# Loads of the experts' weights issued by SyncE at fixed steps instead of by ScalarE in its program

## What was changed

The register load and the two transfers move from ScalarE's program into SyncE's. For the first three tiles the steps stay as they are. For tile u from the fourth on, SyncE issues them three steps after the step of tile u - 3, and first waits until ScalarE has read the bank g of tile u - 3, which ScalarE had by its own order before. Buffers, sizes and all else stay.

```diff
+            def weights(m, u):
+                if u == 0:
+                    due(sp, s_sorted, m, 2)
+                    apart()
+                if u >= WA:
+                    sp.wait_ge(*read(m, f"g{u - WA}"))
+                    apart()
+                e = sp.value_load(expert_of[0:1, parity(m), u:u + 1], min_val=0, max_val=NE - 1)
+                tall = a["w_exp"][bass.ds(e, 1)].rearrange("o p f -> p (o f)")
+                sp.dma_start(w_up[:, u % WA, :], tall[:, 0:2 * F]).then_inc(s_up[u % WA].sem, 16)
+                sp.dma_start(w_down[:, u % WB, :], tall[:, 2 * F:3 * F + MF]).then_inc(s_down[u % WB].sem, 16)
+
             def experts(m, t):
                 if m is None:
                     return
+                for u in range(NU):
+                    if t == (T_W + 2 * u if u < WA else TILE[u - WA] + 3):
+                        weights(m, u)
                 for u in range(NU):
...
-            def weights(m, u):
-                e = act.value_load(expert_of[0:1, parity(m), u:u + 1], min_val=0, max_val=NE - 1)
-                tall = a["w_exp"][bass.ds(e, 1)].rearrange("o p f -> p (o f)")
-                act.dma_start(w_up[:, u % WA, :], tall[:, 0:2 * F]).then_inc(s_up[u % WA].sem, 16)
-                act.dma_start(w_down[:, u % WB, :], tall[:, 2 * F:3 * F + MF]).then_inc(s_down[u % WB].sem, 16)
-
             def tile_up(m, u):
...
                 ins.then_inc(frees(name), 1)
-                if u + WA < NU:
-                    weights(m, u + WA)
...
-                for u in range(WA):
-                    if t == T_W + 2 * u:
-                        if u == 0:
-                            due(act, s_sorted, m, 2)
-                            act.sem_inc(s_sp.sem, 1)
-                        weights(m, u)
```

## The computation

```python
x = x + conv_scan(group_norm(x))        # depthwise 3x3, 256 channels x 16 states, scan over 2304 tokens
t = tokens(x)
t = t + linear_attention(layer_norm(t)) # 8 heads of 16
u = layer_norm(t)
top_logits, top_idx = top_k(u @ Wg, 2)  # 2 of 8 experts for each token
C = sum(one_hot(top_idx) * softmax(top_logits))
h = einsum('bsd,edf->bsef', u, W1)      # F = 384
g = einsum('bsd,edf->bsef', u, W3) + b3
t = t + einsum('bse,bsef,efd->bsd', C, silu(h) * g, W2)
```

## Baseline

| | |
|---|---|
| median of 3 runs | 4248.45 us (4237.47 to 4254.57) |
| the profiled execution, and its span | 4259.8 us, 4257.7 us |
| busy: PE, DVE, POOL, ACT | 3281.3, 3117.9, 2942.6, 2565.0 us |
| q1, SyncE's DMA queue | 484.13 MB, 46.5% of the 16 DMA engines' span |
| q10, ScalarE's DMA queue | 203.47 MB, 16.1% |
| w_up and w_down, one transfer | 384.0 KB and 193.5 KB, 344 of each |
| dt_rep, one transfer | 768.0 KB, 384 of them |
| SyncE's longest waits: dt_rep for the scan; u_in for ScalarE's u_out | 1200.2 us, 744.1 us |
| two loads of w_up one after the other, issued at | 1764.24 us and 1768.98 us |

### Its profile

One profiled execution on the slowest core, in us unless ns is written; L12 is line 12 of the kernel. 1 busy time (PEld: TensorE's weight loads), 2 busy tenths in 40 slices (PEclk: granted clock), 3 DMA queues, 4 the chain that ended last, 5 costly groups with the idle time before them and its releaser, 6 DMA issues.

```text
span 4257.7 us, 69497 instructions
## 1 busy us (share of the span) xinstructions
PE 3281.3 (77%) x17432; PEld 1995.0 (47%) x17432; DVE 3117.9 (73%) x5570; ACT 2565.0 (60%) x6151; POOL 2942.6 (69%) x2703
## 2 busy tenths in 40 slices
PE   5687887787798868987788877888688877778381
PEld 2233343343465535653465434655356534567271
DVE  3699998899867987789776988779877897723110
ACT  3465665476567656775576755676467765666151
POOL 1465675857676968679685886669686796757665
PEclk9798997898899979998899978999799988999695
DMA  4865555555787658966687676876588666868493
GB/s 103 194 154 134 145 127 124 135 144 139 189 218 201 144 142 218 235 164 145 169 226 193 146 164 177 219 195 143 140 228 233 154 149 178 221 184 231 117 257 76
DMA packets 464099, 730.07 MB, mean 171 GB/s; under 512 B 58505, under 2 KB 362194, under 8 KB 461522
## 3 DMA queue, kind: packets, MB, share of 16 engines
q1 hardware_dynamic: 313938, 484.13, 46.5%
q10 hardware_dynamic: 99072, 203.47, 16.1%
q0 software_dynamic: 50688, 37.93, 5.2%
HBM read 596.93 MB, written 100.07 MB: 164 GB/s over the span
## 4 chain that ended last, share of the span: by engine, by line
PE 34%; issue 17%; DVE 16%; POOL 14%; ACT 11%; DMA 4%; ACTq 2%; SPq 1%; DVEq 0%; POOLq 0%
PE ps_conv L754 7%; DVE state L1420 6%; PE ps_main L817 5%; POOL prod L627 5%; PE ps_h L921 3%; PE ps_y L831 3%; POOL rows_in L681 3%; PE ps_g L940 3%; DVE ps_x L1407 3%; PE ps_x L768 3%; PE ps_g L933 3%; POOL acc_in L709 3%; ACT dt_rep L1041 2%; ACT big_u L1169 1%; DVE silu L1661 1%
## 5 line engine op out<-in xcount | busy, mean ns | idle before, releaser
L627 POOL TENSOR_TENSOR prod<-state,c_rep 128x384 f32<-128x384 f32 x1536 | 1659.0, 1120 | 937.9 <-DVE state L1420 912.9
L1420 DVE TENSOR_TENSOR_SCAN state<-dt_rep,carry,ps_x 128x384 f32<-128x384 f32 x1280 | 1284.0, 1003 | 0.0
L1407 DVE TENSOR_TENSOR ps_x<-ps_x,db_rep 128x384 f32<-128x384 f32 x1536 | 854.0, 556 | 397.7 <-PE ps_x L768 360.0
L1041 ACT ACTIVATE dt_rep<-dt_rep,vecs 128x384 f32<-128x384 f32 x1536 | 913.3, 611 | 182.0 <-DMA dt_rep<-dt_dram 104.1
L768 PE MATMUL ps_x<-x_stack,copy 96*128 96x384 bf16 x1536 | 546.9, 357 | 392.3 <-DVE state L1420 386.4
L754 PE MATMUL ps_conv<-gx,w_conv 128*128 128x384 f32 x1728 | 695.9, 522 | 8.7 <-DVE parts L1437 6.0
L768 PEld LDWEIGHTS ps_x<-x_stack,copy 96*128 96x128 bf16 x1536 | 154.5, 101 | 882.1 <-DVE state L1420 635.9
L709 POOL DMA_INDIRECT acc_in<-rows_out,row_of x288 | 452.6, 1572 | 97.8 <-issue 46.3
L921 PE MATMUL ps_h<-u_t,w_up 128*128 128x128 f32 x2064 | 325.1, 296 | 188.4 <-DVE silu L1661 170.5
L697 POOL TENSOR_TENSOR hidden<-g_sb,silu 128x384 f32<-128x384 f32 x344 | 363.7, 1060 | 104.4 <-ACT u_out L1227 98.9
L754 PEld LDWEIGHTS ps_conv<-gx,w_conv 128*128 128x128 f32 x1728 | 320.9, 203 | 227.6 <-issue 119.7
(11 more groups left out here) (245 smaller groups left out, 4928.9 us busy)
## 6 DMA issues: line engine op xcount, KB each, us to landing
dt_rep<-dt_dram SPq DMA_DIRECT2D x384, 768.0 KB
w_up<-in_w_exp ACTq DMA_DIRECT2D x344, 384.0 KB
w_down<-in_w_exp ACTq DMA_DIRECT2D x344, 193.5 KB
x_stack<-parts SPq DMA_DIRECT2D x576, 48.0 KB
u_in<-rows_in SPq DMA_DIRECT2D x344, 64.5 KB
rows_out<-u_out SPq DMA_DIRECT2D x344, 64.0 KB
dt_dram<-dt SPq DMA_DIRECT2D x192, 96.0 KB
x_in<-in_x SPq DMA_DIRECT2D x48, 192.0 KB
```

The lines of the kernel that those rows point to most:

```text
L627: pool.tensor_tensor(prod[:, k % HS, :], state[:, k % HS, :], c_rep[:, c % 2, :], ALU.mult).then_inc(s_prod.sem, 1)
L1041: act.activation(dt_rep[:, g % XS, q, :], dt_rep[:, g % XS, q, :], ACT.Exp, scale=decay_rate).then_inc(s_decay.sem, 1)
L1407: dve.tensor_tensor(x_n, x_n, db_rep[:, c % 2, :], ALU.mult).then_inc(s_inflow.sem, 1)
L1420: dve.tensor_tensor_scan(state[:, k % HS, :], dt_rep[:, g % XS, q, :], ps_x[k % XB][:, 0:T], init, ALU.mult, ALU.add).then_inc(s_state.sem, 1)
```

## Measured

Change in run time: -0.27%.

The kernel after takes 4242.67 us (median of 20 runs) against 4254.66 us of the kernel before: a ratio of 0.9973, with a 95% interval of 0.9960 to 0.9986. That is about 12 us, where 60 had been forecast beside the scan and 55 in all. The profiled execution after has a span of 4231.0 us.

The account below looks back on a forecast made before the run. Beside the scan, TensorE and an equally full ScalarE were taken to bound the kernel in a ring. From 4,248 us, 60 returned there and 5 lost in the tail gave about 4,193 us, range 4,115 to 4,262.

Parts of the forecast that it names:

- ScalarE occupied for 90 us of 100: Beside the scan: 68.7 to 70.1 us busy plus 20.5 us of issuing make ScalarE as full as TensorE.
- The spacing of 4.74 us between tiles: Beside the scan: loads of w_up lie about 4.74 us apart, so 100 us hold about 21 tiles.
- ScalarE in a ring with TensorE through silu: Beside the scan: next ps_h waits for VectorE's silu (170.5 us), which waits for ScalarE's tanh (193.6 us).
- 40% of TensorE's idle time comes back, 60 us: Beside the scan, seven images: of about 150 us TensorE idle time, 40% returns, 60 us.
- SyncE's new wait holds little up: SyncE's program: it already waits for the same bank reading about a step earlier, so the new wait delays little.
- 5 us lost in the tail: Last image's tail: small u_out stores stand behind 577 KB of weights in one queue, perhaps costing 5 us.
- The strongest way to the other side: One shared queue: dt_rep and stores land late, 344 tiles lose some 0.2 us each, about 4,315 us; slower by over 0.5%: 0.17.

## Review

### Why the prediction was wrong

The direction was right and the size was not: about 60 us were to come back beside the scan and 5 to be lost at the end. The change gave 12 us (4242.67 us against 4254.66, ratio 0.9973, interval 0.9960 to 0.9986).

The main cause: beside the scan, little that sets the time waited for ScalarE's issuing. With no weights loaded from the sixth tile of each image on, so that nearly all of the issuing and of this traffic was left out, the whole kernel took 4221.38 us (ratio 0.9916, interval 0.9899 to 0.9933). Issuing and traffic together were worth 28 to 43 us over the whole kernel, so no way of issuing these loads could be expected to give 60 beside the scan. TensorE's idle time, out of which the 60 us were to come, hardly shrank. For the stretches in which the tiles of the first five images run beside the scans (us in sum, busy time by engine), before, after, and with the weights not loaded:

```profile
sum 1219.90, PE 1061.38 PEld 739.29 DVE 875.70 ACT 828.10 POOL 875.76; mean PE 212.28 PEld 147.86 DVE 175.14 ACT 165.62 POOL 175.15
sum 1198.50, PE 1048.21 PEld 727.18 DVE 881.36 ACT 819.61 POOL 874.92; mean PE 209.64 PEld 145.44 DVE 176.27 ACT 163.92 POOL 174.98
sum 1206.20, PE 1054.95 PEld 734.21 DVE 881.67 ACT 819.60 POOL 874.73; mean PE 210.99 PEld 146.84 DVE 176.33 ACT 163.92 POOL 174.95
```

TensorE was idle for 158.5 us before, 150.3 after and 151.2 without the loads: some 8 us came back there. With filler on ScalarE that takes as long as the issuing did, and the loads left to SyncE, the kernel took 4252.82 us (ratio 0.9991, interval 0.9975 to 1.0007): ScalarE's time is worth about 8 us, and the intervals leave open whether more or less.

Point by point:

- **ScalarE occupied for 90 us of 100.** This step failed first. The prediction added 976 ns of issuing for each tile, 336 us in all, to ScalarE's busy time. In the trace of before they overlap: the issue of w_up starts while the activation of the same engine runs (start, us).

```profile
1764.22 0.38 ACT L1227 ACTIVATE u_out<-ps_g,u_in 128x128 f32<-128x128 f32 x1
1764.24 0.35 ACTq L1201 DMA_DIRECT2D w_up<-in_w_exp  x1
...
1764.74 0.34 ACTq L1202 DMA_DIRECT2D w_down<-in_w_exp  x1
...
1765.27 0.49 ACT L1132 ACTIVATE y_sq<-ps_main 128x384 f32<-128x384 f32 x1 [0.67 <-issue]
```

  Of the 1.28 us that the load and both issues take with their register steps (sum of the medians of their rows), 0.67 us show as idle here. The rows of ScalarE's waits put down to "issue", idle time that nothing in the profile explains, sum to 176 us before and 48.5 after: the change took some 128 us of idle time from ScalarE, not 336. The Trainium skill, Perfetto Trace Analysis, section Sequencer Loop, has the sequencer push an engine's instruction into a queue and read on; the two starts 0.02 us apart agree with it.

  The spacing of 4.74 us between tiles was misread as well: it came from one pair of loads. The second image's 43 tiles take 240.8 us, 5.6 us each, so that even by the prediction's own sum issuing would fill 17 us of 100 and not 20.5.

- **ScalarE in a ring with TensorE through silu.** This step failed as well. The ring was to run from TensorE's product ps_h over ScalarE's tanh and VectorE's silu back to the next ps_h. The 193.6 us for which VectorE's silu waits for ScalarE's tanh were read from a row of the whole span. By windows of the kernel before, they lie in the last three images (one line from each of three windows, from 3569.4, 3800.8 and 4027.8 us on):

```profile
DVE silu L1661 <- ACT silu L1212: 28.4, 13, 5.2
...
DVE silu L1661 <- ACT silu L1212: 76.9, 22, 24.8
...
DVE silu L1661 <- ACT silu L1212: 86.1, 35, 4.0
```

  together 191.4 us, and of the first 28.4 us 20.9 come behind the start of the last scan (3731.0 us). The window of the second image (1599.6 to 1840.4 us) has no such wait: there the tanh was ready before VectorE came to its step. ScalarE's freed time became a longer wait for TensorE: u_t, the turned rows that ScalarE copies out of ps_h, waited 14.8 us before and 31.4 after in that image, and TensorE's wait for silu stayed at 23.0 and 25.6 us.

- **40% of TensorE's idle time comes back, 60 us.** Mis-sized, because of the two steps above. Of the 158.5 us some 8 came back, 5%. That the prediction's idle time of about 150 us is near the measured one is luck: it counted seven images at 4.74 us a tile, while the scans end in the sixth image's tiles and the tiles are 5.6 us apart. With the last two images issued by ScalarE as before, and the rest by SyncE, the kernel took 4231.37 us (ratio 0.9951, interval 0.9933 to 0.9970): the change is worth about 21 us in the first six images. Between these 21 us and the 8 that the filler took lie about 13 us that no run explains; the intervals are about as wide, and TensorE's clock may have a part in them (last section).

- **SyncE's new wait holds little up.** True beside the scan, not behind it. Where ScalarE had begun the issue of w_up 0.46 us before its own reading of the bank ended (of the tile whose buffer the weights take), SyncE began it 1.70 us after that (medians). Over all tiles 10.8 us were left from the issue to the use of the weights before, and 7.6 after. Beside the scan that was enough: ps_h waited 1.2 us or less for them in each of the first five images. In the last two, where tiles follow each other fastest (43 in 159.5 and 144.0 us), it waited 15.6 and 22.5 us.

- **5 us lost in the tail.** The size was near by luck: the last image's tiles took 144.0 us, 138.0 before, and issuing the last two images' weights from ScalarE gave some 9 us back. The reason was another. No wait for the stores of u_out grew (1.6 us before, none in the rows after); the weights were late. With SyncE issuing one step sooner, behind TensorE's filling of the bank instead of ScalarE's reading, the kernel took 4235.63 us (ratio 0.9951, interval 0.9933 to 0.9970) and the wait for w_up fell from 45.8 to 2.7 us, still with every plain transfer in one queue. The Trainium skill, DMA: Bandwidth & Descriptors, section Issuing engines are not separate DMA queues, says that transfers run on the same 16 DMA engines whoever issues them, and that several issuers save only issue time; the recovery within one queue agrees.

- **The strongest way to the other side**, dt_rep and the stores landing late and each of 344 tiles losing 0.2 us, came true for neither: ScalarE's wait for dt_rep was 104.1 us before and 104.8 after. It was the weights that came late, for 45 tiles and 48 us of waiting (45.8 us at the matmul, 2.3 at its weight load), most of it in the two images with the least slack.

### What to carry to other kernels

An engine's issuing time should not be added to its busy time unread: here 336 us of issuing went with 128 us of idle time and a gain of 12 us. What it costs is read from the idle time before the engine's next instructions, in the stretch in question, and of that only what another engine waits for. Before a wait from a row of the whole span carries a sum, it is asked for by window: here a wait of 193.6 us belonged to the last three images. When a load moves into another engine's fixed order, its issue is compared with the event that frees the buffer, tile by tile, and the tiles that follow each other fastest are the ones that show the delay.

### What the runs showed of the hardware that was not expected

Stretches of the same work differ by some 3 us within one and the same kernel, and TensorE's clock differs with them. In the run with the last two images issued by ScalarE, the first two images beside the scan read:

```profile
1108.60:1348.80 240.20, 212.23 (x1307) 147.85 (x1307) 176.33 (x281) 164.17 (x435) 174.99 (x173) 0.96 0.83 222
1596.40:1833.70 237.30, 206.85 (x1307) 143.50 (x1307) 176.80 (x281) 164.09 (x435) 175.75 (x173) 0.98 0.83 225
```

The mean granted clock of TensorE is 0.96 in one and 0.98 in the other, and its busy time differs by 5.4 us for the same 1307 matmuls. The second image before and after stands in the same relation (210.27 us at 0.97, 206.41 at 0.98). So part of the 3 to 4 us that an image gained beside the scan may be the clock's; the first image after, 236.9 us long, does not fit, with 210.61 us of TensorE's time at 0.97. In the sums over the first five images, TensorE's busy time for the same matmuls fell by 13.2 us (1061.38 to 1048.21), more than its idle time did, though the profiled execution after is the shortest of its 20. Over whole executions the granted clock has a median of 0.889 in the kernel before (24 runs beside the experiments) and 0.892 in the kernel after (20 runs), and within the kernel before an execution at 0.885 took 4271.71 us and one at 0.893 took 4247.25. So part of the 12 us may be the clock's too. Whether ScalarE's lighter program has any part in the clock stays open: with the weights issued one step sooner, where ScalarE issues as little, the median is 0.890.
